# Two conditioned transformer blocks: the static orders of all engines laid out anew, and the dummy matmuls placed differently

## What was changed

Almost every number of `PLACES` is new. The second block's conditioning (`cond` and `ada` of layer 1) is placed at 25.67 to 27.1, where it stood at 9.65 to 14.2. The dummy products between the first conditioning products and after the first turn are taken out, and the table of other dummy products differs.

```diff
 PLACES = (
     {
...
-        "cond": {0: (5.07,), 1: (5.42,)},
-        "ada": {0: (6.04,), 1: (9.63,)},
+        "cond": {0: (5.46,), 1: (5.92,)},
+        "ada": {0: (6.4,), 1: (8.34,)},
...
-        "turn_hat": {0: (5.83, 8.39, 11.97, 13.07), 1: (25.91, 31.94, 36.52, 41.19)},
+        "turn_hat": {0: (6.42, 9.48, 10.46, 13.14), 1: (26.12, 31.88, 36.46, 41.13)},
...
-        "masked": {0: (7.96, 10.46, 15.31, 19.09)},
+        "masked": {0: (8.18, 11.84, 14.61, 20.75)},
...
-        "v": {0: (10.02, 12.21, 21.12, 24.34)},
+        "v": {0: (9.04, 12.27, 21.41, 17.7)},
...
-        "scores": {0: (10.97, 14.71, 19.61, 24.88), 1: (11.38, 17.05, 20.52, 23.75)},
+        "scores": {0: (10.84, 15.13, 19.75, 24.24), 1: (11.24, 15.53, 20.15, 24.64)},
...
     {
-        "cond": {0: (9.65,), 1: (13.3,)},
-        "ada": {0: (10.33,), 1: (14.2,)},
+        "cond": {0: (26.35,), 1: (25.67,)},
+        "ada": {0: (27.1,), 1: (26.92,)},
...
-        "masked": {0: (41.53, 49.86, 55.09, 59.97)},
+        "masked": {0: (41.9, 49.51, 54.09, 57.89)},
...
-        "scores": {0: (45.51, 53.62, 58.3, 62.88), 1: (45.91, 55.61, 58.7, 63.98)},
+        "scores": {0: (45.02, 52.63, 58.41, 62.45), 1: (45.42, 53.06, 57.04, 63.39)},
...
-        "pv": {0: (52.92, 60.92, 64.58, 68.28)},
+        "pv": {0: (54.61, 59.01, 63.99, 67.77)},
...
 WARM = {
-    ('masked', 0, 0, 0): 7, ('turn_gate', 1, 2, 0): 3,
+    ('masked', 0, 0, 0): 5, ('turn_hat', 0, 2, 0): 2, ('turn_gate', 1, 2, 0): 4,
 }
...
-BUSY = (8, 2, 3)
+BUSY = 8
...
             def ada_product(layer, c, part):
                 dst = free_bank("cond", layer, c, part)
-                if not (layer or part):
-                    keep_busy(BUSY[0])
+                if nth("cond", layer, c, part) == 1:
+                    keep_busy(BUSY)
...
                 last.then_inc(vec_ready, 1)
-                if not (layer or part):
-                    keep_busy(BUSY[1])
...
                 turn_tiles(dst, lambda t: x_hat[:, c, t], vec_ready)
-                if (layer, c, part) == (0, 0, 0):
-                    keep_busy(BUSY[2])
```

More of the change, by code:

```diff
@@ L68 @@
     {
-        "silu": {0: (4.19,)},
-        "consts": {0: (3.65,)},
-        "zero": {0: (8.12,)},
-        "cond": {0: (5.07,), 1: (5.42,)},
-        "ada": {0: (6.04,), 1: (9.63,)},
[L74 to L77, removed]
-        "turn_hat": {0: (5.83, 8.39, 11.97, 13.07), 1: (25.91, 31.94, 36.52, 41.19)},
@@ L79 @@
-        "mod": {0: (6.36, 9.15, 12.92, 13.86), 1: (27.19, 32.38, 37.04, 41.76)},
-        "shift": {0: (7.26, 9.67, 13.51, 14.38), 1: (27.71, 32.9, 37.56, 42.67)},
-        "masked": {0: (7.96, 10.46, 15.31, 19.09)},
-        "mask": {0: (8.6, 11.09, 15.95, 19.97)},
-        "plain": {0: (8.62, 12.64, 16.54, 21.57)},
-        "copy": {0: (10.04, 13.28, 17.39, 22.2)},
-        "v": {0: (10.02, 12.21, 21.12, 24.34)},
-        "copy_v": {0: (10.65, 12.84, 21.76, 24.98)},
-        "move_v": {0: (11.06, 13.56, 22.17, 25.39)},
@@ L115 @@
-        "ff2": {0: (32.4, 37.27, 41.96, 48.14)},
-    },
-    {
-        "cond": {0: (9.65,), 1: (13.3,)},
-        "ada": {0: (10.33,), 1: (14.2,)},
[L120 to L126, removed]
-        "masked": {0: (41.53, 49.86, 55.09, 59.97)},
[L128 to L133, removed]
-        "scores": {0: (45.51, 53.62, 58.3, 62.88), 1: (45.91, 55.61, 58.7, 63.98)},
[L135 to L141, removed]
-        "pv": {0: (52.92, 60.92, 64.58, 68.28)},
[L143 to L158, removed]
@@ new lines @@
+        "silu": {0: (4.64,)},
+        "consts": {0: (4.1,)},
+        "zero": {0: (8.66,)},
+        "cond": {0: (5.46,), 1: (5.92,)},
+        "ada": {0: (6.4,), 1: (8.34,)},
+        "stat": {0: (3.72, 5.36, 7.44, 6.58), 1: (22.66, 28.34, 33.58, 37.9)},
+        "aggr": {0: (4.5, 6.26, 8.52, 7.3), 1: (23.3, 29.33, 34.09, 38.41)},
+        "rstd": {0: (4.84, 6.61, 8.87, 8.06), 1: (23.64, 29.67, 34.43, 38.88)},
+        "hat": {0: (5.74, 7.82, 9.69, 10.55)},
+        "turn_hat": {0: (6.42, 9.48, 10.46, 13.14), 1: (26.12, 31.88, 36.46, 41.13)},
@@ new lines @@
+        "mod": {0: (6.96, 10.21, 11.07, 13.58), 1: (26.58, 32.33, 37.08, 41.7)},
+        "shift": {0: (7.48, 10.73, 11.59, 14.1), 1: (27.1, 32.85, 37.6, 42.61)},
+        "masked": {0: (8.18, 11.84, 14.61, 20.75)},
+        "mask": {0: (8.81, 12.47, 15.61, 21.39)},
+        "plain": {0: (8.61, 12.71, 17.27, 16.84)},
+        "copy": {0: (10.26, 14.5, 17.91, 17.48)},
+        "v": {0: (9.04, 12.27, 21.41, 17.7)},
+        "copy_v": {0: (10.6, 15.34, 22.84, 18.83)},
+        "move_v": {0: (11.01, 15.75, 23.25, 19.24)},
@@ new lines @@
+        "scores": {0: (10.84, 15.13, 19.75, 24.24), 1: (11.24, 15.53, 20.15, 24.64)},
+        "max": {0: (11.57, 15.87, 20.49, 24.98), 1: (12.2, 16.5, 21.12, 25.61)},
+        "diag": {0: (12.39, 16.68, 21.3, 25.79)},
+        "shifted": {0: (13.61, 18.23, 22.65, 27.12)},
+        "exp_turned": {0: (14.84, 19.34, 23.76, 28.59)},
+        "sub": {1: (12.93, 17.36, 22.06, 27.28)},
+        "exp": {1: (13.92, 18.25, 23.11, 28.01)},
+        "turn": {1: (14.6, 18.92, 23.85, 28.72)},
+        "pv": {0: (16.13, 21.94, 28.64, 29.88)},
@@ new lines @@
+        "inv": {0: (17.1, 23.04, 29.5, 30.73)},
+        "norm": {0: (17.96, 23.44, 29.89, 31.12)},
+        "fold": {0: (18.43, 24.46, 30.36, 31.59)},
+        "proj": {0: (19.23, 25.24, 31.02, 32.11)},
+        "gate": {0: (19.87, 26.21, 31.93, 32.75), 1: (34.72, 39.45, 44.28, 49.72)},
+        "turn_gate": {0: (21.18, 26.8, 32.54, 36.69), 1: (35.8, 40.04, 47.32, 50.37)},
+        "res": {0: (21.72, 27.88, 33.12, 37.42), 1: (36.24, 40.59, 47.77, 51.22)},
+        "neg": {1: (23.79, 29.76, 34.38, 38.7)},
@@ new lines @@
+        "center": {1: (24.38, 30.41, 35.17, 39.62)},
+        "hat_pool": {1: (24.62, 30.65, 35.41, 39.86)},
+        "ff1": {0: (28.12, 35.36, 39.38, 44.06),
+                1: (30.59, 34.93, 40.7, 44.49),
+                2: (31.45, 36.03, 40.27, 46.02),
+                3: (29.36, 34.5, 38.95, 46.45)},
+        "gelu": {0: (30.37, 36, 40.01, 44.7),
+                 1: (31.22, 35.56, 41.33, 45.13),
+                 2: (32.08, 36.66, 40.9, 46.65),
+                 3: (30.76, 35.13, 39.58, 47.08)},
@@ new lines @@
+        "ff2": {0: (32.77, 37.22, 42.33, 47.78)},
+    },
+    {
+        "cond": {0: (26.35,), 1: (25.67,)},
+        "ada": {0: (27.1,), 1: (26.92,)},
+        "stat": {0: (36.7, 41.05, 48.45, 51.68), 1: (62.46, 68.28, 71.37, 73.7)},
+        "aggr": {0: (37.76, 41.56, 48.95, 52.47), 1: (62.97, 68.92, 72.09, 74.21)},
+        "rstd": {0: (38.18, 41.91, 49.3, 53.23), 1: (63.31, 69.26, 72.85, 74.71)},
+        "hat": {0: (38.93, 42.65, 50.7, 54.59)},
+        "turn_hat": {0: (39.81, 47.55, 51.69, 55.76), 1: (66.76, 71.27, 75.66, 76.75)},
+        "mod": {0: (40.25, 48.1, 52.13, 56.54), 1: (70.27, 71.75, 76.24, 77.33)},
+        "shift": {0: (40.77, 48.62, 52.65, 57.06), 1: (71.12, 72.27, 76.76, 77.86)},
+        "masked": {0: (41.9, 49.51, 54.09, 57.89)},
+        "mask": {0: (42.54, 50.14, 54.72, 58.52)},
+        "plain": {0: (41.47, 49.94, 53.66, 60.59)},
+        "copy": {0: (42.11, 51.96, 54.29, 61.22)},
+        "v": {0: (46.88, 51.92, 55.32, 60.15)},
+        "copy_v": {0: (47.51, 52.88, 57.12, 60.92)},
+        "move_v": {0: (47.92, 53.29, 57.53, 61.33)},
+        "scores": {0: (45.02, 52.63, 58.41, 62.45), 1: (45.42, 53.06, 57.04, 63.39)},
+        "max": {0: (45.75, 53.36, 59.45, 63.19), 1: (46.38, 53.99, 57.83, 64.3)},
+        "diag": {0: (46.57, 54.18, 60.27, 64.01)},
+        "shifted": {0: (50.69, 56.08, 61.49, 65.24)},
+        "exp_turned": {0: (52.38, 57.39, 62.59, 66.47)},
+        "sub": {1: (47.11, 55.11, 58.85, 65.16)},
+        "exp": {1: (49.12, 56.54, 60.34, 65.89)},
+        "turn": {1: (50.09, 57.22, 61.17, 66.91)},
+        "pv": {0: (54.61, 59.01, 63.99, 67.77)},
+        "inv": {0: (55.71, 60.08, 64.9, 68.66)},
+        "norm": {0: (56.1, 60.73, 65.76, 69.06)},
+        "fold": {0: (56.88, 62.12, 66.57, 69.93)},
+        "turn_rows": {0: (57.64, 63.05, 67.22, 70.45)},
+        "rows": {0: (58.43, 63.88, 67.86, 70.95)},
+        "proj": {0: (59.72, 64.7, 68.51, 71.5)},
+        "gate": {0: (60.36, 66.2, 69.56, 72.23), 1: (75.87, 76.97, 80.5, 81.36)},
+        "turn_gate": {0: (61.02, 66.99, 70.13, 72.8), 1: (76.98, 77.89, 81.15, 81.93)},
+        "res": {0: (61.78, 67.52, 70.61, 73.24), 1: (77.67, 78.34, 81.73, 82.38)},
+        "neg": {1: (63.82, 69.5, 72.6, 74.5)},
+        "center": {1: (65.01, 70, 73.59, 75.45)},
+        "hat_pool": {1: (65.25, 70.24, 73.83, 75.69)},
+        "ff1": {0: (71.93, 73.74, 78.12, 78.99), 1: (72.36, 73.03, 77.46, 78.56)},
+        "gelu": {0: (73.84, 74.62, 78.76, 79.62), 1: (74.23, 75.01, 78.09, 79.19)},
+        "ff2": {0: (74.79, 75.89, 79.42, 80.28)},
+        "out": {0: (78.12, 78.79, 82.18, 82.83)},
```

## The computation

```python
def block(x, c, w):                      # 16 heads of 8 channels
    ada = silu(c) @ w.ada + b_ada        # six vectors of 128 for each sequence
    shift1, scale1, gate1, shift2, scale2, gate2 = split(ada, 6)
    h = layernorm(x) * (1 + scale1) + shift1
    q, k, v = h @ w.q, h @ w.k, h @ w.v
    a = softmax(scaled(q @ k.T)) @ v     # inside each sequence and head
    x = x + gate1 * (a @ w.o + b_o)
    h = layernorm(x) * (1 + scale2) + shift2
    return x + gate2 * (gelu(h @ w.ff1 + b1) @ w.ff2 + b2)
```

## Where the time went without the edit

| | before |
|---|---|
| runs, median (lowest to highest) | 94.38 us (93.29 to 95.83) |
| profiled execution: its time, its span | 92.84 us, 91.0 us |
| TensorE (PE) busy | 82.0 us, 90% |
| VectorE (DVE) busy | 68.9 us, 76% |
| ScalarE (ACT) busy | 45.5 us, 50% |
| GpSimd (POOL) busy | 38.7 us, 42% |
| chain that ended last: PE, DVE, ACT | 71%, 14%, 5% |

### One profiled run, no edit

One profiled execution on the slowest core, in us unless ns is written; L12 is line 12 of the kernel. 1 busy time (PEld: TensorE's weight loads), 2 busy tenths in 40 slices (PEclk: granted clock), 3 DMA queues, 4 the chain that ended last, 5 costly groups with the idle time before them and its releaser, 6 DMA issues.

```text
span 91.0 us, 3566 instructions
## 1 busy us (share of the span) xinstructions
PE 82.0 (90%) x1470; PEld 61.6 (68%) x1470; DVE 68.9 (76%) x215; ACT 45.5 (50%) x94; POOL 38.7 (42%) x65
## 2 busy tenths in 40 slices
PE   5979689999999899999999999999985798989960
PEld 5979478766676568878787866847744475667730
DVE  5487957769998983879851998799989699767160
ACT  4200548685763296151687699394780280251600
POOL 7335534540343751538740451532464008686000
PEclk9999999999999999999999999999999999999999
DMA  1999401220011200000000200112010000000213
GB/s 29 363 304 333 176 0 40 54 53 1 7 30 42 71 1 0 0 7 0 0 4 0 55 17 0 46 43 56 20 49 7 0 7 4 0 0 0 72 50 115
DMA packets 3712, 4.68 MB, mean 51 GB/s; under 512 B 752, under 2 KB 3184, under 8 KB 3696
## 3 DMA queue, kind: packets, MB, share of 16 engines
q1 hardware_dynamic: 3552, 4.33, 14.9%
q10 hardware_dynamic: 144, 0.12, 0.4%
HBM read 2.74 MB, written 0.52 MB: 36 GB/s over the span
## 4 chain that ended last, share of the span: by engine, by line
PE 71%; DVE 14%; ACT 5%; DMA 3%; POOL 2%; issue 2%; DVEq 0%; POOLq 0%
PE work L805 12%; PE work L797 10%; PE slot L727 9%; PE work L681 8%; PE work L700 8%; PE slot L747 7%; PE work L710 5%; PE work L765 4%; ACT masked_T L451 4%; PE work L673 3%; DMA x_tok<-x_dram 3%; PE work L786 3%; DVE x_tok L629 2%; PE work L642 2%; DVE gated L621 2%
## 5 line engine op out<-in xcount | busy, mean ns | idle before, releaser
L484 ACT ACTIVATE hidden<-work,vec 128x256 f32<-128x256 f32 x24 | 10.7, 474 | 15.2 <-PE work L797 15.2
L407 POOL TENSOR_TENSOR rstd<-mean_var,half_neg 128x2 f32<-128x2 f32 x16 | 11.2, 699 | 15.0 <-DVE mean_var L538 14.8
L422 POOL TENSOR_TENSOR diag<-vec,row_max 128x512 f32<-128x512 f32 x8 | 8.4, 1051 | 16.9 <-DVE row_max L564 16.9
L430 POOL TENSOR_TENSOR x_mod<-x_mod,ada 128x256 f32<-128x256 f32 x16 | 9.8, 616 | 12.0 <-DVE x_mod L555 11.9
L797 PE MATMUL work<-x_mod,w 128*128 128x256 f32 x48 | 13.6, 391 | 0.3
L727 PE MATMUL slot<-masked_T,plain_T 32*32 32x128 f32 x512 | 11.2, 274 | 0.3 <-ACT plain_T L457 0.3
L621 DVE SCALAR_TENSOR_TENSOR gated<-work,vec,ada 128x256 f32<-128x256 f32 x16 | 7.7, 480 | 5.0 <-PE work L805 3.7
L805 PE MATMUL work<-hidden,w 128*128 128x256 f32 x48 | 11.4, 381 | 0.0
L797 PEld LDWEIGHTS work<-x_mod,w 128*128 128x128 f32 x48 | 8.3, 190 | 2.9 <-DVE x_tok L629 0.9
L727 PEld LDWEIGHTS slot<-masked_T,plain_T 32*32 32x32 f32 x512 | 7.5, 103 | 3.6 <-issue 2.4
L451 ACT ACTIVATE masked_T<-work,vec 128x256 f32<-128x256 f32 x16 | 6.3, 474 | 6.7 <-PE work L700 6.7
(11 more groups left out here) (60 smaller groups left out, 140.7 us busy)
## 6 DMA issues: line engine op xcount, KB each, us to landing
v_own<-v_tok SPq DMA_DIRECT2D x32, 36.0 KB, 1.9
w<-weights_dram SPq DMA_DIRECT2D x2, 384.0 KB, 5.0
w<-weights_dram SPq DMA_DIRECT2D x1, 576.0 KB, 6.1
x_tok<-x_dram SPq DMA_DIRECT2D x4, 128.0 KB, 3.2
out_dram<-x_tok SPq DMA_DIRECT2D x4, 128.0 KB, 2.2
w<-weights_dram SPq DMA_DIRECT2D x2, 192.0 KB, 5.0
w<-weights_dram SPq DMA_DIRECT2D x1, 320.0 KB, 6.9
vec<-vectors_dram ACTq DMA_DIRECT2D x1, 118.0 KB, 2.9
```

Source lines behind the costliest of these rows:

```text
L407: pool.tensor_tensor(rstd[:, c], mean_var[:, c, :, 1], half_neg[:], ALU.pow).then_inc(rstd_ready, 1)
L422: pool.tensor_tensor(diag[:, c, pair].rearrange("p (n q) -> p n q", q=SEQ), eye.unsqueeze(1).broadcast_to([P, PAIR * CT * HPG, SEQ]), row_ ...
L430: pool.tensor_tensor(by_seq(x_mod[:, c]), by_seq(x_mod[:, c]), ada_of(layer, 3 * part + SHIFT, c), ALU.add).then_inc(mod_ready, 1)
L484: act.activation(hidden[:, c, f], bank_of("ff1", layer, c, f)[:, 0:CW], GELU[layer], bias=column(B_FF1[layer] + f)).then_inc(act_taken, 1)
```

## On the chip

New time over old: 0.960, so faster.

The kernel after takes 90.38 us (median of 4 runs, 89.14 to 91.97), the kernel before 93.84 us beside it (93.29 to 95.83): a ratio of 0.960 (95% interval 0.953 to 0.968) between their undisturbed runs. The profiled execution took 89.69 us and its span is 87.9 us, 3.1 us shorter.

The account below looks back on a forecast made before the run. The prediction took TensorE to bound most of the kernel, with VectorE and the chain through it taking over at 65 to 75 us; 94.38 - 1.5 + 0.2 - 0.3 = 92.8 us, range 91.0 to 94.9.

Parts of the forecast that it names:

- The dummies at the start: Before the first masked product: removing 1.65 us of dummy products, not coming off entirely, was counted as 1.5 us gained.
- Six new dummy passes: Four ahead of a later turn, near the 1.0 us mask wait, and two late in the tail: 0.2 us lost.
- Orders and moved conditioning: Conditioning only moved to where TensorE is full, no gain; bursts set apart at 65 to 70 us, 0.3 us gained.
- Conditioning moved: Second block's conditioning, 0.85 us after the mask wait and a like burst later, moved where TensorE is full: no gain.
- The 1.7 us wait for VectorE's att: Longest wait at 65 to 70 us, read as for VectorE's att; only 0.3 us counted from short gaps there.
- The dangers named: Engines waiting for each other in the VectorE-bound stretch, or clock falling without dummies: either 3 us net, 97 us; slower 0.12.

## Review

### Why the prediction was right in direction and too small

The kernel fell from 93.84 to 90.38 us. The forecast was 92.8 us, with a range from 91.0 to 94.9, so the direction was right, but the gain counted on, 1.6 us, was less than half of what came. The main cause of the outcome is the new orders of the engines' work between 10 and 69 us, worth 1.5 of the 3.1 us between the two traces; the dummies taken out ahead of the first masked product gave 0.9, and a shorter stand, in which TensorE had no next instruction to run, about 0.5.

- *The dummies at the start, 1.5 us.* Right in mechanism, somewhat too large. From the start of the first conditioning product to that of the first masked product it took 4.29 us before and 2.99 after, 1.3 us less; VectorE's and GpSimd's work in between, which was estimated at 1.2 us and now sets the time, took 1.19 us (7.20 to 8.39 us). The conditioning began 0.27 us later in the profiled run, and 0.94 us were left when the first pass of the masked product ended. That the rest of the kernel passes such a gain on was right too: on the old orders, with dummy columns in fewer and longer products, taking these dummies out was worth 1.1 us in the mean of few times, and in the traces of these two runs a shift at 10 us was there in full at the end.
- *Six new dummy passes, 0.2 us against.* Too small: four of them ran behind the wait for the mask, not in it, and held the next turn from 10.75 to 11.30 us. The 1.5 us of the orders are net of this.
- *Orders and moved conditioning, nothing but 0.3 us at the bursts.* This step failed. It rested on TensorE being busy 4.98 of 5 us, taken to mean that moving its work changes nothing. But that is one window, from 40 to 45 us, taken for the whole middle; at 10 to 15 us TensorE of the kernel before was busy 3.99 of 5 us, at 25 to 30 us 4.66. Between the first masked product and 69 us the kernel after does the same passes in 1.54 us less. It is not a chance of two executions: two further traces without any stand, one on the old orders and one on the new, differ by 2.43 us from the first masked product to the end, of which 0.86 us is a transfer that came late in the old one, so 1.6 us are left for the orders. Some 1.0 us of the 1.54 are waits that were there to be seen: TensorE's waits there sum to 0.84 us, before to 1.83 (behind the mask 0.56 and not 1.01; for `v_own` none and not 0.34). The rest, some 0.5 us, came off stretches without a wait, and its cause is argued, not tried: passes are drawn out at changes between full-array products and bursts of small tiles (0.63 us and not 0.43 for two passes of 256 columns behind a burst), and there are 33 such changes instead of 37. The granted clock was 1.00 in those windows in both.
- *Conditioning moved, nothing gained in sum.* With the second block's conditioning alone put back to its early place, it delayed the later steps by 1.48 us and gave back 0.37 us in the one trace taken; the later place fills time in which TensorE waited 0.37 and 0.48 us. Times of 89.83 and 90.59 us beside 89.14 and 89.69 don't fix how much of the 1.5 us it carries; which of the other moves carry the rest stays open.
- *The 1.7 us wait for VectorE's att.* This reading was wrong, and with it the belief that nothing could be had there. TensorE stood for its next 256 instructions. In the kernel before, after, and in runs with blocks of instructions moved, a stand of this kind came behind the same instruction count, 2,753 rows, whatever step that was, 2.2 to 2.65 us after the fetch of a block began. With the dummy columns of the old kernel held in fewer products, so that blocks began 56 instructions later, the wait was gone and the product ran 1.2 us ahead of the `att` it was said to wait for. What the profile named is what happened to end last, `att` at 71.04 us, before TensorE went on at 71.11 us.
- *What the stand was worth.* Its absence saved 1.2 us at the end on the old orders and 0.7 us on the new; the change shortened it from 1.66 to 0.88 us and so took about 0.5 us. It did not remove it, and nothing in the change was aimed at it: this part of the gain is luck.
- *The dangers named, 3 us the other way.* The 3 us were the author's estimate. No engines came to wait for each other: the chain that ended last is 80% TensorE and 6% VectorE, where it was 71% and 14%. The clock did not fall in the profiled run of the kernel after until 86.8 us, where the work had ended. In two other runs it did, right behind a stand of 1.4 and 1.65 us: 3.41 us at a granted 0.5 in each, the window mean 0.66, and one of them lost 1.5 us across it, not 3. Behind the 1.66 us of the kernel before, and behind 1.42 us in one more run, it did not fall. That it hangs on the dummies was not shown: of the two runs in which it fell, one had fewer of them behind the first conditioning product and the other all those of before.

The traces show the size of a block, 16,384 bytes and 256 rows a packet, and that its fetch is not always hidden: stands of 0.40 to 1.66 us are seen where bursts of tiny passes (128 instructions in 0.77 us) use up a block.

### What to carry to other kernels

Compare two orders by when the same work is done, not by an engine's busy share in one window: beside a window of 4.98 of 5 us stood others of 3.99 and 4.66, and stretches without a wait still gave up some 0.5 us. When a wait on TensorE is put down to another engine, look up in the program whether that instruction waits for it at all, and whether TensorE's weight loads show "issue" at that place (1.74 us of it in the kernel before); then count instructions, and look for the same stand at a distance of a multiple of 256 instructions, as here behind rows 1,985 and 2,753. Such a stand can be moved by inserting or merging instructions far ahead of it, but filler is not free: 55 tiny products at the start took 6.07 us, far more than the stand cost.

### What the runs showed of the hardware

Stands of TensorE behind a block of instructions, from the trace's records (start and length in us of the packet that fetches the block, next instruction; the last column is the time from the start of the packet to that instruction):

| kernel | rows before | fetch from | took | next instruction | from fetch start |
|---|---|---|---|---|---|
| before | 2,753 | 68.57 | 1.23 | 71.11 | 2.54 |
| after | 2,753 | 66.60 | 1.06 | 69.15 | 2.55 |
| before, 7 tiny products, fewer dummies | 2,753 | 68.17 | 1.23 | 70.82 | 2.65 |
| before, blocks moved by 48 instructions | 2,753 | 72.12 | 1.18 | 74.73 | 2.61 |
| before, moved by 48, fewer dummies | 2,753 | 69.96 | 1.12 | 72.56 | 2.60 |
| before, fewer dummies, in longer products | 1,985 | 58.27 | 1.04 | 60.81 | 2.54 |
| after, conditioning early | 2,753 | 70.64 | 0.93 | 72.83 | 2.19 |

Data landed late right behind an instruction fetch. In four runs on the old orders one or two packets of the copy into `v_own` landed after all the others of their transfer, each time 1.1 to 1.25 us after an instruction packet had ended: at 29.73 us (others by 28.97, fetch ended 28.56), 29.43 (28.46; 28.18), 30.69 (29.06; 29.61) and 31.57 (29.97; 30.40). TensorE waited 0.34, 0.50, 1.21 and 1.18 us there. Why the two go together wasn't tried.

TensorE's clock rises after very different times, 4.1 to 16.2 us here. In the kernel after and in the run with the conditioning put back the same instructions run up to 10 us, and the passes of the first dummies are 0.213 us apart in both; but the first record of the upper level is at 4.8 us in the kernel after, and in the other only at 13.2 us (a window ahead of it reads 1.00, as nothing is on record there), so that its first conditioning products took 2.77 us instead of 1.52:

```profile
5.15 2.77 PE L673 MATMUL work<-s_cond,w 128*128 128x32 f32 x12 [0.33 <-DVE s_cond L507]
```

In the run that began with 110 passes of 32 x 32 tiles (6.07 us) it rose at 16.2 us.
